# Subtracting y's mean on ScalarE and making x1 by row on VectorE, in a fused attention and FFN kernel

## The diff under test

y's mean is negated on VectorE into a small new buffer, 128x4. ScalarE adds it to y, row of 128x128 by row, in the place where the gelus of the first hidden layer go from block 1 to block 2 (ahead of the loop: between the sum of the weights' low halves and the activations of v). VectorE no longer normalizes y and adds x in a second operation, but multiplies the centred y by the inverse root and adds x in one operation per row. The new buffer is allocated behind all large ones. `keep_busy` before chunk 1's mix is called with 2 products instead of 4.

```diff
-WARM_UP, WAIT_SPLIT, WAIT_WEIGHTS = 7, 1, 4
+WARM_UP, WAIT_SPLIT, WAIT_WEIGHTS = 7, 1, 2
...
-        y_hat = sb("y_hat", [P, TILES, DIM])
+        y_less_mean = sb("y_less_mean", [P, TILES, DIM])
...
         rstd = {n: sb(f"rstd_{n}", [P, 2 * TILES]) for n in NORMS}
+        minus_mean = sb("minus_mean", [P, TILES])
...
+            def centre_y(i):
+                act.wait_ge(minus_mean_set, i + 1)
+                for t in range(TILES):
+                    last = act.activation(y_less_mean[:, t, :], y_att[:, t, :], ACT.Identity,
+                                          bias=minus_mean[:, t:t + 1])
+                last.then_inc(y_centred, 1)
+
...
             sum_ffn_low(4)
+            centre_y(0)
             activations_v(1)
...
                 gelus(i - 1, h1_ps, C_SH1, g1_hi, g1_hi_set, blocks=range(2))
                 if ahead:
                     round_x_hat(i + 1)
+                centre_y(i)
                 gelus(i - 1, h1_ps, C_SH1, g1_hi, g1_hi_set, blocks=range(2, KF))
...
                 statistics("att", i, of(y_att))
-
-            def y_normalize(i):
+                dve.tensor_scalar(minus_mean[:, :], mv["att"][:, :, 0], -1.0, None, ALU.mult).then_inc(minus_mean_set, 1)
+
+            def add_x(i):
                 dve.wait_ge(rstd_done["att"], i + 1)
-                normalize("att", y_hat, of(y_att), y_hat_set)
-
-            def add_x(i):
-                dve.wait_ge(y_hat_set, i + 1)
+                dve.wait_ge(y_centred, i + 1)
                 dve.wait_ge(res_loaded, 16 * i + 16)
                 if follows_another(i):
                     dve.wait_ge(x1_kept, i)
-                dve.tensor_tensor(flat(x1), flat(y_hat), flat(x_res), ALU.add).then_inc(x1_set, 1)
+                for t in range(TILES):
+                    last = dve.scalar_tensor_tensor(x1[:, t, :], y_less_mean[:, t, :], rstd["att"][:, t:t + 1],
+                                                    x_res[:, t, :], ALU.mult, ALU.add)
+                last.then_inc(x1_set, 1)
...
             square_relu(1)
-            y_normalize(0)
             add_x(0)
...
                     low_x_hat(i + 1)
-                y_normalize(i)
                 low_gelu1(f, 2)
                 add_x(i)
                 low_gelu1(f, 3)
```

More of the change, by code:

```diff
@@ L217, in build @@
         mix_ps, gated_set = sem("mix_ps"), sem("gated_set")
-        proj_ps, y_att_set, y_hat_set, x1_set, x1_hat_set = (
-            sem("proj_ps"), sem("y_att_set"), sem("y_hat_set"), sem("x1_set"), sem("x1_hat_set"))
+        proj_ps, y_att_set, minus_mean_set, y_centred, x1_set, x1_hat_set = (
+            sem("proj_ps"), sem("y_att_set"), sem("minus_mean_set"), sem("y_centred"), sem("x1_set"),
+            sem("x1_hat_set"))
         x1_kept, x1t_ps, x1t_hi_set, x1t_lo_set = (
```

## The computation

```python
x = x + norm(attention(norm(x)))          # y = attention(...); x1 = x + norm(y)
x = x + norm(ffn(norm(x)))

def attention(x):                         # x: [16, 256, 128]
    n = layernorm(x, ln_g, ln_b)
    v, gate = split(silu(n @ W_h + b_h))  # 256 each
    qk = silu(n @ W_qk + b_qk)
    quad_q, lin_q, quad_k, lin_k = (qk * gamma[h] + beta[h] for h in range(4))
    quad = relu(quad_q @ quad_k.T / 32 + rel_bias) ** 2 @ v      # inside a group
    lin = lin_q @ (lin_k.T @ v / 256)                            # over the sequence
    return (gate * (quad + lin)) @ W_out + b_out + x

def ffn(x):
    h = silu(x @ w1.T * s1) * (x @ w2.T * s2)
    h = gelu(h @ h1.T * sh1)
    h = gelu(h @ h2.T * sh2)
    return h @ w3.T * s3
```

## The kernel as it stood

| what | value |
|---|---|
| median of 3 runs | 294.16 us (293.56 to 294.44) |
| the profiled execution | 293.86 us |
| its span in the trace | 292.0 us |
| mean granted clock of TensorE | 0.995 |
| TensorE, matmuls (PE) | 278.4 us busy, 95% |
| VectorE (DVE) | 238.0 us busy, 82% |
| ScalarE (ACT) | 177.5 us busy, 61% |
| GpSimd (POOL) | 111.7 us busy, 38% |
| the chain that ended last | PE 77%, ACT 11%, DVE 6%, DMA 2%, issue 2% |

### Profiler output for the unedited kernel

How to read it: one execution, slowest core, us unless ns; L and a number is a source line. 1 busy time by engine, 2 the same in 40 slices (tenths; PEclk the granted TensorE clock), 3 DMA queues, 4 the chain that set the end, 5 groups by cost and what they waited for, 6 DMA issues and landing times.

```text
span 292.0 us, 4896 instructions
## 1 busy us (share of the span) xinstructions
PE 278.4 (95%) x1530; PEld 235.0 (80%) x1530; DVE 238.0 (82%) x713; ACT 177.5 (61%) x292; POOL 111.7 (38%) x123
## 2 busy tenths in 40 slices
PE   7899789999999999999999999999999999999990
PEld 3789678888888888888888888888888888778990
DVE  3878889869997898869898798869898678768845
ACT  2787256583469555583477645593575744686980
POOL 5164471345413473325513463324613434103601
PEclk9999999999999999999999999999999999999997
DMA  6759200102001020101101020010200020000101
GB/s 154 245 223 364 71 2 1 37 0 73 3 0 36 0 72 0 34 2 35 37 0 36 0 72 0 0 36 0 72 0 0 0 72 0 2 0 0 38 2 40
DMA packets 14924, 12.83 MB, mean 44 GB/s; under 512 B 928, under 2 KB 13216, under 8 KB 14912
## 3 DMA queue, kind: packets, MB, share of 16 engines
q1 hardware_dynamic: 13392, 9.33, 10.5%
q0 software_dynamic: 864, 2.88, 2.9%
q10 hardware_dynamic: 656, 0.46, 0.7%
HBM read 10.57 MB, written 2.10 MB: 43 GB/s over the span
## 4 chain that ended last, share of the span: by engine, by line
PE 77%; ACT 11%; DVE 6%; DMA 2%; issue 2%; POOL 0%; SPq 0%; DVEq 0%; POOLq 0%; ACTq 0%
PE bank L418 23%; PE bank L419 23%; PE bank L391 9%; PE bank L401 5%; PE bank L366 3%; ACT L620 3%; PE bank L359 3%; PE bank L373 2%; ACT gelu_t L676 2%; DMA ident<-in_identity 2%; ACT qk_t L620 2%; ACT h_hi L678 1%; PE bank L481 1%; ACT z_t L684 1%; PE bank L409 1%
## 5 line engine op out<-in xcount | busy, mean ns | idle before, releaser
L676 ACT ACTIVATE gelu_t<-bank,vec 128x512 f32<-128x512 f32 (+1 forms) x72 | 47.0, 653 | 49.8 <-PE bank L419 49.1
L418 PE MATMUL bank<-h_hi,ffn_hi 128*128 128x512 f32 (+1 forms) x180 | 66.0, 375 | 0.0
L419 PE MATMUL bank<-h_lo,ffn_hi 128*128 128x512 f32 (+1 forms) x180 | 64.7, 368 | 0.0
L418 PE MATMUL bank<-g_hi,ffn_hi 128*128 128x512 f32 (+1 forms) x144 | 51.5, 367 | 0.0
L419 PE MATMUL bank<-g_lo,ffn_hi 128*128 128x512 f32 (+1 forms) x144 | 51.3, 366 | 0.0
L668 ACT ACTIVATE silu_h<-bank,vec 128x512 f32<-128x512 f32 (+1 forms) x36 | 23.0, 641 | 29.2 <-PE bank L419 29.2
L1118 POOL TENSOR_TENSOR rstd_x<-arg_x,minus_half 128x4 f32<-128x4 f32 (+1 forms) x17 | 22.0, 1298 | 47.8 <-DVE arg_x L777 42.0
L418 PEld LDWEIGHTS bank<-h_hi,ffn_hi 128*128 128x128 f32 x180 | 34.0, 189 | 6.2 <-issue 1.4
L419 PEld LDWEIGHTS bank<-h_lo,ffn_hi 128*128 128x128 f32 x180 | 34.0, 189 | 4.7
L1148 POOL TENSOR_SCALAR h_hi<-silu_h 128x512 fp32r<-128x512 f32 (+1 forms) x36 | 26.6, 740 | 24.0 <-DVE silu_h L913 24.0
L933 DVE TENSOR_TENSOR h_lo<-gelu_t,h_hi 128x512 fp32r<-128x512 f32 (+1 forms) x36 | 25.8, 732 | 11.8 <-ACT h_hi L678 11.6
(11 more groups left out here) (134 smaller groups left out, 547.0 us busy)
## 6 DMA issues: line engine op xcount, KB each, us to landing
ffn<-in_ffn_w SPq DMA_DIRECT2D x5, 512.0 KB, 5.4
ffn_hi<-in_ffn_w POOLq DMA_DIRECT2D x5, 512.0 KB, 6.9
x_in<-in_x SPq DMA_DIRECT2D x7, 256.0 KB, 2.7
x_res<-in_x SPq DMA_DIRECT2D x7, 256.0 KB, 2.9
out_x<-y_out SPq DMA_DIRECT2D x7, 256.0 KB, 2.5
att<-in_att_w SPq DMA_DIRECT2D x1, 320.0 KB, 4.9
ffn<-in_ffn_w SPq DMA_DIRECT2D x1, 256.0 KB, 7.3
ffn_hi<-in_ffn_w POOLq DMA_DIRECT2D x1, 256.0 KB, 8.5
```

Of the source, the lines that this page charges most:

```text
L418: pe.matmul(ps, ffn_hi[:, w], hi, start=start, stop=False)
L419: return pe.matmul(ps, ffn_hi[:, w], lo, start=False, stop=stop)
L676: act.activation(gelu_t[:, m, s], bank[b0 + m][:, s], ACT.Gelu, scale=col(scale + m))
```

## Measured

Slower: a run takes 0.95% more time than it did.

The changed kernel took 297.27 us in the median of 21 runs (296.34 to 298.21), and the kernel before, run beside it, 294.31 us. The ratio is 1.0095, with a 95% interval of 1.0083 to 1.0108: slower by 3.0 us. The profiled execution took 297.11 us with a span of 295.3 us and a granted clock of 0.994.

What follows compares the result with a forecast made beforehand. The prediction took TensorE, busy for 95% of the span, to bound the kernel. Its terms, 2.1 + 1.2 - 0.45, came to about 2.9 us more, for a forecast of 297.0 us with a range of 293.3 to 299.5 us.

Steps and rivals of the forecast that it cites:

- That TensorE bounds, and other engines count only where a product waits: Whole kernel: TensorE is busy for 95% of the span; ScalarE and VectorE matter only where a product waits for them.
- The cost of the four operations: ScalarE ahead of the gelus of block 2, first hidden layer: 0.25 to 0.30 us each, 1.0 to 1.2 us for four.
- 0.2 us of waiting at block 2 in a loop step: First hidden layer: block 2's low part ends near 152.3 us, so TensorE waits about 0.2 us for it.
- 0.15 us more from the four additions by row between the low parts of blocks 2 and 3: VectorE in a loop step: additions of about 1.1 us stand where 0.68 us stood, adding some 0.15 us of waiting.
- The sum of the loop: Waits in the loop: 0.35 us in each of six steps, 2.1 us more.
- 1.2 us in the last step, since x1 comes about a microsecond later and TensorE already waited for it: Last step: TensorE already waited 0.19 us for x1's normalization; x1 comes about a microsecond later, adding 1.2 us.
- 0.45 us back for two unread products: Ahead of the loop: two of four unread products go; four took 1.19 us, so 0.45 us comes off.
- The sum, 2.9 us more: Whole kernel: 2.1 us in the loop plus 1.2 in the last step less 0.45 ahead of the loop.
- The way to the other side: Block 2: if the four operations take only 0.8 us, no step waits, giving 293.4 us; chance of faster 0.18.

## Afterwards

### Why the prediction held, and where its steps were off

The main cause: ScalarE's four operations of 128x128 (1.28 us busy) delay the gelu of block 2 of the first hidden layer by 1.17 us, and TensorE, which in the loop otherwise never pauses there, waits for that block's low part. With these four operations left out (the mean is then not subtracted) and all else of the change kept, a step of the loop took 33.50 us and the kernel 0.9985 of the time before (0.9962 to 1.0008). With them, the changed kernel's step takes 33.84 us, against 33.51 before, and its time is 1.0095 of that before. The four operations alone, added to the kernel before, gave 33.80 and 33.82 us a step and a ratio of 1.0104 (1.0065 to 1.0142).

- **That TensorE bounds, and other engines count only where a product waits.** Right. VectorE's busy time fell by 4.1 us and nothing came of it.
- **The cost of the four operations, estimated at 1.0 to 1.2 us.** Right: the gelu behind them starts 1.17 us after the first of them does (150.27 to 151.44 us). Their busy time is longer, 1.28 us, as each overlaps what follows it; the record of one is 0.417 us (median). The Trainium skill, page "ScalarE: Activation LUTs", section "What ACT_TABLE_LOAD costs", gives 280 ns + 0.833 ns per column for an operation with a bias column, with 93 ns of overlap between neighbours; an estimate from that page is 0.387 us for one and 1.27 us for four with three overlaps. The trace agrees with the sum, though not with the single record.
- **0.2 us of waiting at block 2 in a loop step.** Right in place, a little small. The wait is 0.22 us, and the next product follows 0.08 us late, 0.30 us in all.
- **0.15 us more from the four additions by row between the low parts of blocks 2 and 3.** This step failed. The low part of block 3 ended at 155.08 us, and the product that needs it started at 155.50, with the usual spacing from the one before: no wait. The prediction had not counted the slack there: TensorE makes eight products between its first use of block 2 and its first use of block 3 (152.33 and 154.15 us in the kernel before), so that block 3's low part used to be ready 1.2 us early. In the changed kernel it was ready 0.42 us early, which would be 0.12 us without the 0.30 us that TensorE had lost at block 2. Instead a low part of the second hidden layer came late and cost some 0.16 us a step, and the linear scores waited 0.15 us less for GpSimd. The two nearly cancel, so that a step lost 0.33 us where 0.35 us had been forecast. The sum of the loop, about 2.0 us by the traces against 2.1, is near for partly the wrong reasons.
- **1.2 us in the last step, since x1 comes about a microsecond later and TensorE already waited for it.** Right in its cause, 0.2 us too much in size: 1.0 us from the last mix to the FFN's first product in halves (27.00 against 25.99 us), and x1's normalization started 0.98 us later. TensorE spends 0.68 us of it at block 2, where its product already came 0.13 us late in the kernel before, which the prediction doesn't name, and 0.3 us in a longer wait for x1 (0.50 us against 0.19). With one addition instead of four by row, and the centring in place, the stretch took 26.58 us, so 0.6 us are the centring's and 0.4 us the additions'. Without the centring the additions by row cost nothing there (25.95 us).
- **0.45 us back for two unread products.** Right: 0.46 us, from the sums' product to the mix, and with four products in the changed kernel the distance was 1.15 us again.
- **The sum, 2.9 us more.** The stretches give 2.0 + 1.0 - 0.46, about 2.5 us; the medians give 3.0 us over 21 runs and 2.7 us in a later comparison. What is left, 0.2 to 0.5 us, has no cause that is shown. Some of it lies at the end: from the FFN's first product in halves to the end of the span, the changed kernel took 31.8 us in one trace and 31.7 in another, the kernel before 31.5, and the kernel without the four operations 31.7. The prediction had no such term, so that its total came within 0.1 us is in part luck.
- **The way to the other side: if the four took only 0.8 us, no step would wait, and the time would be 293.4 us.** It did not come: they delayed the gelu by 1.17 us. The kernel without them had no wait at block 2 in any step, but in the last step it still waited 0.41 us for x1. And the 293.4 us do not follow from the median: 294.16 - 0.45 is 293.7.

### What to carry to other kernels

Before work goes from a busy engine to an idle one, look at what that engine does next and who waits for it. ScalarE was idle for 39% of the span, yet a delay of 1.17 us just ahead of the gelu of block 2 was more than the slack behind it (about 0.9 us, as the kernel without the four operations shows), and the rest came out on TensorE's path, seven times. And a saving on an engine with slack (VectorE, 4.1 us here) is no gain.

Look also at which product waits. The one that came late at block 2 reads the rounded part, not the low one: TensorE's program waits for both parts ahead of the pair. With the wait for the low part put between the two products, 0.23 us later, most of the 0.22 us of waiting in a loop step might go; that is an estimate from the spacing of the products, and no run shows it.

A delay put elsewhere isn't gone: with the same four operations behind the gelus, the wait at block 2 was gone, but a step took 34.53 us, since VectorE had to wait for them and its later results came late.

### What the runs showed of the hardware that had not been expected

A wait of TensorE ahead of a product costs a bit more than the wait. The product after that one starts 0.30 or 0.31 us later instead of 0.23, behind waits of 0.09 us as behind one of 0.98, so that a wait of 0.22 us cost 0.30 us. The weights of the product that waited were loaded from 153.55 us, 0.03 us ahead of it, where about 0.22 us is usual.

VectorE and GpSimd held each other up for whole operations, and did not slow each other evenly. With the centring put later in the loop, GpSimd's addition of b_out (163.14 to 165.42 us) took 2.28 us instead of 1.29, beside two low parts on VectorE at their usual 0.68 us each. The first operation of x1's normalization started at 164.18 us, behind those two, and took 1.32 us, where the median is 0.34: it ended at 165.50, 0.08 us after GpSimd's addition, and the other three took their usual time. In the kernel before and in the changed one it was a low part that took 1.30 and 1.32 us instead of 0.68. The Trainium skill, page "SBUF — State Buffer", section "Who interferes with whom", says that VectorE and GpSimd share a pair of ports that one instruction holds until it is done, and that VectorE's `tensor_scalar`, the operation of this normalization, can take it. The trace agrees, with 1.32 us for the operation that was held up.
